# ScalarE's waits for the last stores, moved from the end of its program inside the block to behind the block

## What was changed

The block is opened by a `with` statement of its own, so that it is left earlier, and the eight waits stand behind it, on ScalarE's queue. The functions of the engines are one level further in and otherwise as they were. So the engines meet while the last stores are still in flight, and then ScalarE alone waits for them.

```diff
-        block = ctx.enter_context(nc.Block())
-
-        @block.sync
-        def _(sp):
...
+        with nc.Block() as block:
+            @block.sync
+            def _(sp):
...
-        @block.scalar
-        def _(act):
...
-                    if s % SPAN == SPAN - 1:
-
-                        act.wait_ge(odd_drained, DRAINED_FREE + 2 * tile + 2)
-                        act.wait_ge(even_drained, DRAINED_FREE + 2 * tile + 2)
-                        at = s - SPAN + 1
-                        act.dma_start(out_rows[:, bass.ds(tile - SPAN + 1, SPAN), :],
-                                      ring[:, at:s + 1]).then_inc(stored[s // SPAN], DMA)
-            for s in range(0, TILES_PER_TURN, SPAN):
-                act.wait_ge(stored[s // SPAN], turns * DMA)
+            @block.scalar
+            def _(act):
...
+                        if s % SPAN == SPAN - 1:
+
+                            act.wait_ge(odd_drained, DRAINED_FREE + 2 * tile + 2)
+                            act.wait_ge(even_drained, DRAINED_FREE + 2 * tile + 2)
+                            at = s - SPAN + 1
+                            act.dma_start(out_rows[:, bass.ds(tile - SPAN + 1, SPAN), :],
+                                          ring[:, at:s + 1]).then_inc(stored[s // SPAN], DMA)
+
+
+        for s in range(0, TILES_PER_TURN, SPAN):
+            nc.scalar.wait_ge(stored[s // SPAN], turns * DMA)
```

More of the change, by code:

```diff
@@ L78, in subject_mix_kernel @@
         odd_drained = sem("odd_drained")
-        block = ctx.enter_context(nc.Block())
-        @block.sync
-        def _(sp):
-            sp.dma_start(loaded[:], weights.rearrange("n (h l) d -> (n h) (l d)", l=SIDE)).then_inc(weights_loaded, DMA)
-            for s in range(0, TILES_PER_TURN, SPAN):
-                sp.dma_start(ring[:, s:s + SPAN], x_rows[:, s:s + SPAN, :]).then_inc(x_loaded[s // SPAN], DMA)
-            with sp.Fori(0, turns - 1) as turn:
-                for s in range(0, TILES_PER_TURN, SPAN):
[L90 to L195, removed]
@@ new lines, in subject_mix_kernel, with _ @@
+        with nc.Block() as block:
+            @block.sync
+            def _(sp):
+                sp.dma_start(loaded[:], weights.rearrange("n (h l) d -> (n h) (l d)", l=SIDE)).then_inc(weights_loaded, DMA)
+                for s in range(0, TILES_PER_TURN, SPAN):
+                    sp.dma_start(ring[:, s:s + SPAN], x_rows[:, s:s + SPAN, :]).then_inc(x_loaded[s // SPAN], DMA)
+                with sp.Fori(0, turns - 1) as turn:
+                    for s in range(0, TILES_PER_TURN, SPAN):
+                        tile = turn * TILES_PER_TURN + s
+                        sp.wait_ge(stored[s // SPAN], turn * DMA + DMA)
+                        sp.dma_start(ring[:, s:s + SPAN], x_rows[:, bass.ds(tile + TILES_PER_TURN, SPAN), :]
+                                     ).then_inc(x_loaded[s // SPAN], DMA)
+            @block.gpsimd
+            def _(pool):
+                nc.gpsimd.memset(ones[:], 1.0).then_inc(ones_ready, 1)
+                pool.wait_ge(ones_ready, 1)
+                for j in range(quarters):
+                    part = slice(j * QUARTER, (j + 1) * QUARTER)
+                    if j:
+                        pool.wait_ge(pick_ready, j)
+                    nc.gpsimd.affine_select(pick[part, :, :, 0, :], ones[part, :], [[1, pairs], [-HALF, 2], [-1, HALF]],
+                                            ALU.is_equal, 0.0, base=0, channel_multiplier=4).then_inc(pick_ready, 1)
+                pool.wait_ge(pick_ready, quarters)
+                for g in range(2):
+                    part = slice(g * HALF, (g + 1) * HALF)
+                    if g:
+                        pool.wait_ge(unit_ready, g)
+                    nc.gpsimd.affine_select(unit[part, :], ones[part, :wide], [[1, 2], [-1, mixed]],
+                                            ALU.is_equal, 0.0, base=0, channel_multiplier=2).then_inc(unit_ready, 1)
+                pool.wait_ge(subjects_loaded, DMA)
+                pool.wait_ge(table_ready, 2)
+                with pool.Fori(0, turns) as turn:
+                    for s in range(TILES_PER_TURN):
+                        k = s % SELECT_BUFS
+                        tile = turn * TILES_PER_TURN + s
+                        for g in range(2):
+                            part = slice(g * HALF, (g + 1) * HALF)
+                            subject = pool.value_load(subject_row[0:1, bass.ds(2 * tile + g, 1)],
+                                                      min_val=0, max_val=n_subjects - 1)
+                            if g == 0:
+                                pool.wait_ge(product_ready, PRODUCT_FREE + tile - SELECT_BUFS + 1)
+                            nc.gpsimd.tensor_copy(selected[part, k:k + 1, :],
+                                                  table[part, bass.ds(subject, 1), :]).then_inc(weights_selected, 1)
+            @block.tensor
+            def _(pe):
+                pe.sem_inc(product_ready, PRODUCT_FREE)
+                pe.wait_ge(pick_ready, quarters)
+                pe.wait_ge(pick_doubled, 1)
+                pe.wait_ge(weights_loaded, DMA)
+                for n in range(2):
+                    for r in range(pairs):
+                        for j in range(quarters):
+                            part = slice(j * QUARTER, (j + 1) * QUARTER)
+                            at = j * BANK + n * wide
+                            last = nc.tensor.matmul(
+                                weights_by_pair[:, at:at + wide],
+                                pick[part, r, n].rearrange("p g q -> p (g q)"),
+                                loaded[part, r * wide:(r + 1) * wide],
+                                start=(r == 0), stop=(r == pairs - 1))
+                last.then_inc(weights_spread, 1)
+                with pe.Fori(0, turns) as turn:
+                    for s in range(TILES_PER_TURN):
+                        tile = turn * TILES_PER_TURN + s
+                        k, b = s % SELECT_BUFS, s % PSUM_BUFS
+                        if s % SPAN == 0:
+                            pe.wait_ge(x_loaded[s // SPAN], turn * DMA + DMA)
+                        pe.wait_ge(weights_selected, 2 * tile + 2)
+                        pe.wait_ge(even_drained, DRAINED_FREE + 2 * (tile - PSUM_BUFS) + 2)
+                        pe.wait_ge(odd_drained, DRAINED_FREE + 2 * (tile - PSUM_BUFS) + 2)
+                        for n in range(banks):
+                            for e in range(2):
+                                for g in range(2):
+                                    part = slice(g * HALF, (g + 1) * HALF)
+                                    last = nc.tensor.matmul(
+                                        products[:, b, g, n * BANK:(n + 1) * BANK],
+                                        selected[part, k, e * mixed:(e + 1) * mixed],
+                                        ring[part, s, e * times + n * BANK:e * times + (n + 1) * BANK],
+                                        start=(e == 0), stop=(e == 1))
+                        last.then_inc(product_ready, 1)
+            @block.vector
+            def _(dve):
+                dve.sem_inc(even_drained, DRAINED_FREE)
+                dve.wait_ge(pick_ready, quarters)
+                nc.vector.tensor_copy(pick[:, :, :, 1, :], pick[:, :, :, 0, :]).then_inc(pick_doubled, 1)
+                dve.wait_ge(unit_ready, 2)
+                dve.wait_ge(weights_spread, 1)
+                for e in range(2):
+                    nc.vector.tensor_tensor(
+                        table[:, :, e * mixed:(e + 1) * mixed].rearrange("p n (b m) -> p n m b", b=2),
+                        weights_by_pair.rearrange("p (n e m b) -> p n e m b", n=n_subjects, e=2, b=2)[:, :, e],
+                        unit[:, e * mixed:(e + 1) * mixed].rearrange("p (m b) -> p m b", b=2).unsqueeze(1).to_broadcast(
+                            [channels, n_subjects, HALF, 2]),
+                        ALU.add).then_inc(table_ready, 1)
+                with dve.Fori(0, turns) as turn:
+                    for s in range(TILES_PER_TURN):
+                        tile = turn * TILES_PER_TURN + s
+                        dve.wait_ge(product_ready, PRODUCT_FREE + tile + 1)
+                        for b in range(2):
+                            nc.vector.tensor_copy(ring[0:HALF, s, b * times:(b + 1) * times],
+                                                  products[b * HALF:(b + 1) * HALF, s % PSUM_BUFS, 0, :]
+                                                  ).then_inc(even_drained, 1)
+            @block.scalar
+            def _(act):
+                act.dma_start(subject_row[:], subjects.rearrange("(a b) -> a b", a=1)).then_inc(subjects_loaded, DMA)
+                act.sem_inc(odd_drained, DRAINED_FREE)
+                with act.Fori(0, turns) as turn:
+                    for s in range(TILES_PER_TURN):
+                        tile = turn * TILES_PER_TURN + s
+                        act.wait_ge(product_ready, PRODUCT_FREE + tile + 1)
```

(6 more changed lines are left out.)

## What the kernel has to compute

```python
# x: (128, 128, 1024) float32, subjects: (128,) int32 in 0..7, weights: (8, 128, 128) float32
w = weights[subjects]
out = jnp.einsum('bct,bcd->bdt', x, w)
return x + out
```

## Where the time went without the edit

| what | value |
|---|---|
| time, median of 3 runs | 324.7 us (324.68 to 325.45) |
| the profiled execution: its time | 324.61 us |
| the profiled execution: span from the first to the last instruction | 322.7 us |
| DMA traffic | 134.80 MB, mean 418 GB/s over the span |
| PE (TensorE) busy | 246.9 us, 77% |
| DVE (VectorE) busy | 160.5 us, 50% |
| ACT (ScalarE) busy | 133.8 us, 41% |
| POOL (GpSimd) busy | 55.1 us, 17% |
| one load, issue to landing | 2048 KB, 21.9 us (median) |
| one store, issue to landing | 2048 KB, 43.8 us (median) |

### Profiler output for the unedited kernel

The page is one execution under the profiler, slowest core; times in us unless marked ns, Lnnn a source line. Parts: engine busy times, 40 slices in busy tenths (PEclk is TensorE's granted clock), DMA queues, the critical chain, the costliest instruction groups (busy, mean ns, idle before and its releaser), DMA issues.

```text
span 322.7 us, 3936 instructions
## 1 busy us (share of the span) xinstructions
PE 246.9 (77%) x1088; PEld 119.6 (37%) x1088; DVE 160.5 (50%) x131; ACT 133.8 (41%) x132; POOL 55.1 (17%) x140
## 2 busy tenths in 40 slices
PE   3289999999988786678786888666799686986500
PEld 3244444444444443334333434333344242542200
DVE  0417677677675265653355464446517366363600
ACT  1016466566664243444244443435506244242400
POOL 5032122122121011111111111111102011000000
PEclk9969999999999799999798899999959799798955
DMA  7999999999999999999999999999999999999995
GB/s 285 430 419 420 401 426 430 423 429 430 423 430 429 424 432 427 424 432 427 426 431 428 426 430 428 425 430 429 424 431 429 426 429 429 426 430 428 427 430 216
DMA packets 17559, 134.80 MB, mean 418 GB/s; under 512 B 1041, under 2 KB 1042, under 8 KB 1170
## 3 DMA queue, kind: packets, MB, share of 16 engines
q1 hardware_dynamic: 8848, 67.64, 50.1%
q10 hardware_dynamic: 8706, 67.11, 49.1%
HBM read 67.63 MB, written 67.11 MB: 418 GB/s over the span
## 4 chain that ended last, share of the span: by engine, by line
DMA 42%; PE 41%; issue 5%; DVE 4%; POOL 1%; ACT 1%; DVEq 1%; POOLq 0%; ACTq 0%; SPq 0%
PE products L165 39%; DMA out<-ring 28%; DMA ring<-x 13%; DVE ring L193 3%; PE products L144 2%; ACT ring L208 1%; POOL pick L105 1%; DVEq L44 1%; DVE table L180 1%; POOLq L124 0%; POOL selected L129 0%; ACTq L216 0%; POOL ones L98 0%; DVE pick L176 0%; DVEq L187 0%
## 5 line engine op out<-in xcount | busy, mean ns | idle before, releaser
L165 PE MATMUL products<-ring,selected 64*128 64x512 f32 x1024 | 241.3, 626 | 51.0 <-DVE ring L193 35.3
L193 DVE COPY ring<-products 64x1024 f32<-64x1024 f32 x128 | 156.4, 1222 | 134.6 <-PE products L165 132.7
L208 ACT COPY ring<-products 64x1024 f32<-64x1024 f32 x128 | 128.7, 1005 | 165.0 <-PE products L165 163.4
L165 PEld LDWEIGHTS products<-ring,selected 64*128 64x128 f32 x1024 | 114.9, 198 | 177.0 <-issue 127.7
L129 POOL COPY selected<-table 64x256 f32 x128 | 50.7, 396 | 228.3 <-PE products L165 185.5
L144 PE MATMUL products<-loaded,pick 32*128 32x256 f32 x64 | 5.5, 515 | 4.9 <-DVE pick L176 4.9
L208 ACT ACT_TABLE_LOAD x4 | 5.1, 1283 | 6.0 <-DVE ring L193 2.9
L144 PEld LDWEIGHTS products<-loaded,pick 32*128 32x128 f32 x64 | 4.8, 268 | 5.2 <-POOL pick L105 4.8
L180 DVE TENSOR_TENSOR table<-products,unit 128x1024 f32<-128x1024 f32 x2 | 3.7, 1927 | 5.8 <-PE products L144 5.8
L105 POOL TENSOR_SCALAR_AFFINE_SELECT pick<-ones 32x512 f32<-32x512 f32 x4 | 2.6, 658 | 0.3
L176 DVE COPY pick<-pick 128x512 f32<-128x512 f32 x1 | 0.4, 427 | 4.3 <-POOL pick L105 4.3
## 6 DMA issues: line engine op xcount, KB each, us to landing
ring<-x SPq DMA_DIRECT2D x32, 2048.0 KB, 21.9
out<-ring ACTq DMA_DIRECT2D x32, 2048.0 KB, 43.8
loaded<-weights SPq DMA_DIRECT2D x1, 512.0 KB, 3.6
subject_row<-subjects ACTq DMA_DIRECT2D x1, 0.5 KB
```

Source lines behind the costliest of these rows:

```text
L165: last = nc.tensor.matmul(products[:, b, g, n * BANK:(n + 1) * BANK], selected[part, k, e * mixed:(e + 1) * mixed], ring[part, s, e * time ...
L193: nc.vector.tensor_copy(ring[0:HALF, s, b * times:(b + 1) * times], products[b * HALF:(b + 1) * HALF, s % PSUM_BUFS, 0, :]).then_inc(even_ ...
L208: nc.scalar.copy(ring[HALF:channels, s, b * times:(b + 1) * times], products[b * HALF:(b + 1) * HALF, s % PSUM_BUFS, 1, :]).then_inc(odd_d ...
```

## Forecast, written ahead of the run

The prediction took the last stores alone to bound the kernel's end; 0.5 us behind ScalarE's last wait, less the wait's 0.04, leaves the path: 324.7 - 0.4 = 324.3 us, between 323.6 and 325.0.

## Timing with the edit

The edit hardly moved the run time (-0.3%).

| | before | after |
|---|---|---|
| time, median | 324.76 us (324.32 to 325.45) | 324.05 us (323.75 to 324.86) |
| executions | 11 | 11 |
| ratio after to before | | 0.997, 95% interval 0.9959 to 0.998 |
| profiled execution: span, time | 322.7, 324.61 us | 322.5, 324.05 us |

The ratio means 1.0 us less, between 0.65 and 1.3 us; the medians are 0.71 us apart. So the change gains about 0.3%. It lay on the edge between "no change" and "faster" as the prediction had drawn it, and the gain is more than the 0.4 us of its sum.

The account below looks back on a forecast made before the run.

Parts of the forecast that it names:

- no change: Whole kernel: a time within 0.3% of the kernel before; expected 324.3 us, or 0.13%, chance 0.79.
- faster: Whole kernel: a gain past 0.3%, only where about 0.6 us is won besides beyond the span; chance 0.17.
- The stores set the end: From 306 to 318 us: DMA engines full at 425 and 433 GB/s, so the last store lands where it landed.
- The part inside the span: From ScalarE's last wait (322.2 us) to span end (322.7): 0.5 us leaves the path, less the wait's own 0.04.
- The part beyond the span: The 1.9 us the execution outlasts its span: might hold each engine's work, done early by four; not in the sum.
- about 0.6 us of it: Share of the 1.9 us beyond the span that must be won besides for the gain to pass 0.3%.
- The way to a slower end: After the last wait: a meeting still waits for ScalarE, whose queue stops once, as for 1.59 us early on; 326.3 us, slower 0.04.

## Review

### Why the prediction was right in its direction and range, and too small in its sum

**The cause of the gain.** The kernel ends with stores in flight and no engine computing. Moving ScalarE's waits behind the block took the engines' meeting and ScalarE's branch off the end of that path, and let the other four engines end 18 us early. In the kernel after they meet at 304.1 us, and the last store's wait starts at 322.5. The gain was 1.0 us by the ratio (0.997, interval 0.9959 to 0.998), 0.71 us by the medians (324.76 to 324.05 us). About 0.45 us of it lie inside the span and 0.45 us outside it, in what the time has more than the span; together 0.9 us, inside the interval. With a meeting put back behind the waits the kernel took 324.61 us and its ratio to the kernel before was 0.9991 (0.998 to 1.0002).

**The stores set the end: right.** The prediction held that the last store would land where it landed, as the DMA engines are full from 306 to 318 us and the order of the transfers is untouched. After the change they moved 427 and 429 GB/s from 306 to 318 us, against 425 and 433 before. From 318 us to the end of the span they moved only 62 GB/s after the change and 61 before, so the last wait ends some 4 us behind the full traffic in both kernels, a stretch that the prediction didn't mention and the change left alone. The last wait started at 322.2 us in one profiled execution of the kernel before and at 323.1 in another, at 322.5 in that of the kernel after. The landing differs between executions of one kernel by more than between the kernels.

**The part inside the span: right.** The prediction took the 0.5 us from ScalarE's last wait to the end of the span as what leaves the path, less the wait's own 0.04 us. That is 0.46 us; its sum went on with 0.4. In the kernel after the last wait is the last thing of its span:

```profile
L220 ACTq EVENT_SEMAPHORE  x4: 38/38/38, 307.8 to 322.5; - x4
```

What stood behind it before is priced by two runs: with only a meeting behind the waits there were 0.3 us from the start of the last wait to the end of the span; with the waits in a second block, so with a branch as well, 0.4 to 0.5 us. The 0.2 us more are the time from the branch to the drain behind it, of which the record of the branch (COMPARE_BRANCH) shows 38 ns. The Trainium skill, Advanced Engine Details and Errata, section Control Flow Timing, puts a branch taken always at about 51 ns and a compare-and-branch at about 108 ns. The record here is shorter than both, and the pause from the branch's start to the drain's, 0.2 us, is longer than both; the measured pause decides. In the kernel after, no branch out of the block is recorded at all.

**The part beyond the span: the step that failed.** The prediction left the 1.9 us between span and time (the distance) out of its sum and named "about 0.6 us of it" only as a condition for passing 0.3%. The sum had zero for it, and the measured term is 0.45 us: 1.97 us on average in 95 executions of the kernel before, 1.52 us in 11 of the kernel after. That it depends on the other engines is borne out by the kernel in which all five waited for the stores behind the block, with no meeting: its spans ended as early (median 322.45 us against 322.4), its distance had a median of 1.75 us against 1.50, and it took 324.42 us. Taken together, the seven kernels whose five engines all end behind the last store have median distances of 1.70 to 1.97 us, and the three in which one engine alone waits for it (ScalarE, with and without a further meeting ahead of the block, and SyncE) have 1.35 to 1.50 us. The Trainium skill, Runtime: NRT & Kernel Launch, section The ~15µs preamble/postamble breakdown, names a stage behind the kernel that waits for all engines to be done, about 1.5 us, and a reset of semaphores by each engine, about 1.5 us. Together these would be 3.0 us, more than the whole distance here. No instruction is recorded behind the span, so no run here shows these stages.

**What is not settled.** The distance also depends on something that has nothing to do with who is late. One meeting ahead of the block of the kernel before, which started at 1.1 us, brought it from 1.97 to 1.71 us; the kernels with a single meeting or a block behind had medians of 1.72 to 1.74 us, and some of their executions lay at 2.0 us all the same. With that early meeting in both kernels the move of the waits was worth 0.32 us beyond the span, without it 0.45 us. So at least 0.3 us of the 0.45 go with the move in either setting. The last 0.1 us may come from how the programs lie in memory. One sign of it: a DMA packet of 8 KB that the profile lists as instructions starts 1.85 us behind the span in the kernel before, 1.18 us behind it with the early meeting, 1.50 us behind it in the kernel after, and with the early meeting in the kernel after at 309.4 us, well ahead of the end. That these packets set the distance is not shown, and no run changed the programs' place alone. It is not shown either that all of the 0.45 us lies behind the span and none ahead of it.

**The way to a slower end: did not happen.** The prediction gave 326.3 us for the case that a further meeting of all engines still stood behind ScalarE and its queue stopped for its next instructions after the last wait. The span of the kernel after ends with that wait, and the distance shrank, so neither was seen. Its price was also read wrongly: the 1.59 us from 10.73 us on were no stop. VectorE was busy in all of them, with the first of two additions of 1.93 us, which had started at 10.5 us, and no such instruction packet came between the start of the span and 22 us. The rows of that stretch, by windows and by line:

```profile
10.73:12.32 1.59, 0.00 (x0) 0.00 (x0) 1.59 (x1) 0.00 (x0) 0.00 (x0) 1.00 0.98 417
L180 DVE TENSOR_TENSOR table<-products,unit x2: 1924/1927/1930, 10.5 to 12.3; 128x1024 f32<-128x1024 f32 x2
```

So nothing in the trace gave a price for this way.

### What to carry to other kernels

Where a kernel ends on stores in flight, let the meeting of the engines run while they are under way and let one engine alone wait for them behind it: here 0.9 to 1.0 us of 325, paid once for each launch. Look at the time less the span besides the span itself; an edit at the end of a program can act there, where no instruction is recorded, and in the kernel before its scatter (1.78 to 2.11 us in 95 executions) was far smaller than that of the span (322.4 to 323.8 us). A difference of 0.25 us there can also come from a few instructions more, even at the start of the programs, so compare kernels that have the same ones.

### What the runs showed of the hardware beyond that

A meeting of the five engines took 0.39 us on average in a row of eight, although its instructions last 7 to 51 ns each: most of the time lies between them.

An earlier issue of the last store did not land it earlier. The rows of its issue and of its time to landing, first of the kernel before, then of the kernel after:

```profile
305.46 0.38 ACTq L216 DMA_DIRECT2D out<-ring  x1
out<-ring ACTq DMA_DIRECT2D x1, 2048.0 KB, 16.7
303.39 0.38 ACTq L215 DMA_DIRECT2D out<-ring  x1
out<-ring ACTq DMA_DIRECT2D x1, 2048.0 KB, 19.1
```

It went out 2.07 us earlier and was 2.4 us longer under way. The DMA engines were full from before either issue to 318 us, so it shared them with the stores issued ahead of it, and its landing did not move with its issue. In these two executions the earlier end of the last work, by 2 us, won nothing.
